# Two-layer graph attention: the second layer's accumulator banks alternate, its sums are read in one piece, its tanh moves four chunks down

**Profiler page.** The page is one execution under the profiler, slowest core; times in us unless marked ns, Lnnn a source line. Parts: engine busy times, 40 slices in busy tenths (PEclk is TensorE's granted clock), DMA queues, the critical chain, the costliest instruction groups (busy, mean ns, idle before and its releaser), DMA issues.

```text
span 1478.2 us, 52948 instructions
## 1 busy us (share of the span) xinstructions
PE 1196.6 (81%) x20824; PEld 1159.8 (78%) x20824; DVE 1342.5 (91%) x2154; ACT 1225.8 (83%) x1882; POOL 46.1 (3%) x56
## 2 busy tenths in 40 slices
PE   2719898888898988888888544988888887979795
PEld 2609888888898988888888533988888887979795
DVE  7889999999999999999999688988888888888886
ACT  2168999999999999999999336988878889797974
POOL 0000000000000000000000000000000000000000
PEclk9569898999998989999999776999999999999998
DMA  8949999999999999999982110000000101010000
GB/s 248 384 138 374 378 379 374 378 385 376 385 363 391 377 372 381 377 378 393 376 334 52 26 38 2 2 17 10 22 30 4 30 3 31 3 31 2 16 2 23
DMA packets 97419, 291.42 MB, mean 197 GB/s; under 512 B 26512, under 2 KB 26640, under 8 KB 97296
## 3 DMA queue, kind: packets, MB, share of 16 engines
q1 hardware_dynamic: 94480, 281.19, 51.3%
q0 software_dynamic: 2816, 8.39, 1.9%
HBM read 285.25 MB, written 4.26 MB: 196 GB/s over the span
## 4 chain that ended last, share of the span: by engine, by line
DVE 30%; PE 28%; issue 18%; ACT 14%; DMA 8%; DVEq 1%; ACTq 0%; SPq 0%; POOL 0%; PEldq 0%; POOLq 0%
PE psum L1175 26%; ACT toggle L538 12%; DMA stage<-in_adj_dram 8%; DVE work L900 7%; DVE natural L679 7%; DVE work L936 5%; DVE toggle L931 5%; PE psum L1068 1%; DVE toggle L913 1%; DVE work L787 1%; ACT stage L551 1%; PE psum L1156 1%; DVE parts_g L794 1%; ACT sums L551 0%; DVE tmp L959 0%
## 5 line engine op out<-in xcount | busy, mean ns | idle before, releaser
L1175 PE MATMUL psum<-parts_d,toggle 128*128 128x130 f16 x8192 | 1013.9, 226 | 56.0 <-DVE work L936 55.1
L1175 PE MATMUL psum<-parts_g,work 128*128 128x130 f16 x8192 | 1013.6, 225 | 0.0
L1175 PEld LDWEIGHTS psum<-parts_d,toggle 128*128 128x128 fp8e4 x8192 | 820.5, 100 | 61.9 <-issue 61.9
L1175 PEld LDWEIGHTS psum<-parts_g,work 128*128 128x128 fp8e4 x8192 | 826.7, 101 | 7.1 <-issue 3.1
L538 ACT ACTIVATE toggle<-s_row,steep_d 128x512 uint8 (+1 forms) x1008 | 624.8, 720 | 1.0 <-issue 0.9
L538 ACT ACTIVATE toggle<-stage,steep_d 128x1024 uint8 (+1 forms) x416 | 441.0, 1146 | 41.2 <-PE psum L1175 40.4
L931 DVE TENSOR_TENSOR toggle<-work,toggle 128x1024 int32<-128x1024 int32 x256 | 311.8, 1218 | 74.6 <-ACT toggle L538 72.3
L679 DVE TENSOR_SCALAR natural<-stage 128x1024 uint8<-128x1024 int32 x512 | 335.4, 687 | 4.0 <-DMA stage<-in_adj_dram 2.7
L936 DVE TENSOR_TENSOR work<-work,toggle 128x1024 int32<-128x1024 int32 x256 | 311.4, 1216 | 1.0
L1068 PE MATMUL psum<-pack_w,natural 128*128 128x8 bf16 x4096 | 134.3, 166 | 83.0 <-DVE natural L679 72.6
L1068 PEld LDWEIGHTS psum<-pack_w,natural 128*128 128x128 fp8e4 x4096 | 124.0, 96 | 92.2 <-issue 90.9
(11 more groups left out here) (126 smaller groups left out, 415.0 us busy)
## 6 DMA issues: line engine op xcount, KB each, us to landing
stage<-in_adj_dram SPq DMA_DIRECT2D x512, 512.0 KB, 6.8
s_row<-s_scratch SPq DMA_DIRECT2D x16, 256.0 KB, 7.2
stage<-s_scratch SPq DMA_DIRECT2D x8, 512.0 KB, 3.8
toggle<-in_x_dram SPq DMA_DIRECT2D x4, 512.0 KB, 7.0
x_tile<-in_x_dram POOLq DMA_DIRECT2D x16, 128.0 KB, 5.3
x_scratch<-y_tile POOLq DMA_DIRECT2D x16, 128.0 KB, 5.9
stage<-x_scratch SPq DMA_DIRECT2D x4, 512.0 KB, 5.4
stage<-x_scratch POOLq DMA_DIRECT2D x8, 256.0 KB, 5.8
```

Source lines behind the costliest of these rows:

```text
L1175: ins = nc.tensor.matmul(psum[:, bank, COLS[third]:COLS[third + 1]], mask.bitcast(FP8), parts[e][:, t, :, :].rearrange("p k h -> p (k h)") ...
```

**Old kernel.**

| | us |
|---|---|
| median of 3 runs (lowest, highest) | 1481.57 (1481.42, 1485.49) |
| the profiled execution's own time | 1479.7 |
| its span, first to last instruction | 1478.2 |
| last matmul of the second layer's first, third and last group | 969.47, 1111.51, 1464.68 |

**Computes.**

```
h = maximum(layernorm(x), 0)
Wh = h @ W
e = leaky_relu((Wh @ a1)[:, None] + (Wh @ a2)[None, :], 0.2)
attention = softmax(where(adj > 0, e, -9e15), axis=1)
x = x + elu(attention @ Wh)
```

**Modification.** In the second layer, groups take turns in two sets of banks for the first six accumulators (tiles 0 to 2): even groups banks 0 and 1, odd ones 6 and 7 (`side`). The other ten stay in banks 2 to 5. ACT reads all 16 sums in one piece behind the signs of chunk 2. The tanh stands behind the signs of chunk 13 instead of 9; on DVE step 6 moves to chunk 11, step 5 to 14, step 7 to 15. Since `side` is fixed in the code, PE's and ACT's loops hold two groups a turn: PE makes 4 turns; ACT makes 3, with the first and the last group outside them. PE no longer waits for its last matmul at the end of a group, in either layer: ACT takes `chunk_used` of the last chunk in its stead.

```diff
-    def where(L, r, e):
-        q = 2 * r + e if L == 1 else 3 * r + e
-        return q // 3, q % 3
+    def where(L, r, e, side):
+        if L == 0:
+            return r, e
+        q = 2 * r + e
+        early = q < 3 * OWN_BANKS
+        return q // 3 + (6 if early and side else 0), q % 3
...
-            def take_sums(L, g, r0, r1):
-                if r0 == 0:
-                    act.wait_ge(sums_free, g + (L * LGROUPS[0] + 1))
-                for r in range(r0, r1):
-                    act.wait_ge(bank_done, g * GTS[L] + (L * TILES + last_in_bank(L, r) + 1))
+            def take_sums(L, g, side):
+                gt = GTS[L]
+                act.wait_ge(sums_free, g + (L * LGROUPS[0] + 1))
+                for r in range(gt):
+                    last = last_in_bank(L, r, side)
+                    if last < gt - 1:
+                        act.wait_ge(bank_done, g * (gt - 1) + (L * LGROUPS[0] * (GTS[0] - 1) + last + 1))
+                    else:
+                        act.wait_ge(chunk_used, chunk(L, g, CHUNKS[L] - 1) + (TOG + 1))
...
-                        if L == 1 and c in (1, 2):
-                            take_sums(1, g - 1, 4 * (c - 1), 4 * c)
-                        if L == 1 and c == 9:
+                        if L == 1 and c == 2:
+                            take_sums(1, g - 1, 1 - side)
+                        if L == 1 and c == 13:
                             tanh(1, g - 1)
...
-            with act.Fori(1, LGROUPS[1]) as g:
-                group(1, g, 0, False)
+            with act.Fori(0, LGROUPS[1] // 2 - 1) as h:
+                group(1, h * 2 + 1, 0, False, 1)
+                group(1, h * 2 + 2, 0, False, 0)
+            group(1, LGROUPS[1] - 1, 0, False, 1)
...
-                    if 12 <= c < 15:
-                        finish(1, g, c - 7)
+                    if c == 11:
+                        finish(1, g, 6)
+                    if c == 14:
+                        finish(1, g, 5)
+                    if c == 15:
+                        finish(1, g, 7)
...
-            for step in range(8):
+            for step in (0, 1, 2, 3, 4, 6, 5, 7):
                 finish(1, LGROUPS[1] - 1, step)
...
+                            back = 2 if bank < OWN_BANKS or bank >= 6 else 1
+                            pe.wait_ge(bank_free, g * GTS[1] + (TILES + GT - back * GTS[1] + last + 1))
...
-                    if c == CHUNKS[L] - 1:
-
-                        ins.then_inc(chunk_used, 1)
-                        pe.wait_ge(chunk_used, n + 1 + TOG)
-                        pe.sem_inc(bank_done, 1)
-                    else:
-                        ins.then_inc(chunk_used, 1)
+                    ins.then_inc(chunk_used, 1)
...
-                    with pe.Fori(0, LGROUPS[1]) as g:
-                        group(1, g, 0)
+                    with pe.Fori(0, LGROUPS[1] // 2) as h:
+                        group(1, h * 2, 0, 0)
+                        group(1, h * 2 + 1, 0, 1)
```

More of the change, by code:

```diff
@@ L76, in gat2_kernel @@
     DVE_SIGNS = (2, 1)
+    OWN_BANKS = 2
     H = F + 1
@@ L119, in chunk, with last_in_bank @@
         return g * CHUNKS[L] + (LAYER[L] + c)
-    def where(L, r, e):
-        q = 2 * r + e if L == 1 else 3 * r + e
-        return q // 3, q % 3
-    def last_in_bank(L, r):
-        bank = where(L, r, 1)[0]
-        return max(k for k in range(GTS[L]) if bank in (where(L, k, 0)[0], where(L, k, 1)[0]))
+    def where(L, r, e, side):
[4 more added lines that the diff above has]
+        return q // 3 + (6 if early and side else 0), q % 3
+    def last_in_bank(L, r, side):
+        bank = where(L, r, 1, side)[0]
+        return max(k for k in range(GTS[L]) if bank in (where(L, k, 0, side)[0], where(L, k, 1, side)[0]))
     with ExitStack() as ctx:
@@ L540, in signs @@
                 ins.then_inc(sign_ready, 1)
-            def take_sums(L, g, r0, r1):
-                if r0 == 0:
-                    act.wait_ge(sums_free, g + (L * LGROUPS[0] + 1))
-                for r in range(r0, r1):
-                    act.wait_ge(bank_done, g * GTS[L] + (L * TILES + last_in_bank(L, r) + 1))
+            def take_sums(L, g, side):
[7 more added lines that the diff above has]
+                        act.wait_ge(chunk_used, chunk(L, g, CHUNKS[L] - 1) + (TOG + 1))
                     settled(act)
                     for e in range(2):
-                        bank, third = where(L, r, e)
+                        bank, third = where(L, r, e, side)
                         ins = nc.scalar.activation(sums_of[L][:, r, PARTS * e:PARTS * (e + 1), :].rearrange("p k h -> p (k h)"),
@@ L560, in tanh, with group @@
                 nc.scalar.activation(ex_of[L][:, :, :], hneg_of[L][:, :, :], ACT.Exp).then_inc(tanh_ready, 1)
-            def group(L, g, limit, first):
+            def group(L, g, limit, first, side=0):
                 act.wait_ge(row_in, (g + (L * LGROUPS[0] + 1)) * 16)
@@ L570, in group @@
                         if L == 0 and c == 1:
-                            take_sums(0, g - 1, 0, GTS[0])
+                            take_sums(0, g - 1, 0)
                         if L == 0 and c == 5:
                             tanh(0, g - 1)
-                        if L == 1 and c in (1, 2):
-                            take_sums(1, g - 1, 4 * (c - 1), 4 * c)
-                        if L == 1 and c == 9:
+                        if L == 1 and c == 2:
+                            take_sums(1, g - 1, 1 - side)
+                        if L == 1 and c == 13:
                             tanh(1, g - 1)
@@ L588, in _ @@
             group(0, GROUPS - 1, 0, False)
-            take_sums(0, GROUPS - 1, 0, GTS[0])
+            take_sums(0, GROUPS - 1, 0)
             tanh(0, GROUPS - 1)
@@ L597, in _ @@
             group(1, 0, 0, True)
-            with act.Fori(1, LGROUPS[1]) as g:
-                group(1, g, 0, False)
-            take_sums(1, LGROUPS[1] - 1, 0, GTS[1])
+            with act.Fori(0, LGROUPS[1] // 2 - 1) as h:
+                group(1, h * 2 + 1, 0, False, 1)
+                group(1, h * 2 + 2, 0, False, 0)
+            group(1, LGROUPS[1] - 1, 0, False, 1)
+            take_sums(1, LGROUPS[1] - 1, 1)
             tanh(1, LGROUPS[1] - 1)
@@ L1141, in general, with seed_bank, group @@
                         ins.then_inc(gen_mm[L], 1)
[L1143 to L1148, removed]
-                else:
[L1150 to L1159, removed]
+            def seed_bank(L, g, r, side):
+                for e in range(2):
+                    bank, third = where(L, r, e, side)
+                    if third == 0:
+                        last = last_in_bank(L, r, side)
+                        if L == 0:
+                            pe.wait_ge(bank_free, g * GTS[0] + (r + 1))
+                            width = COLS[2]
+                        else:
+                            back = 2 if bank < OWN_BANKS or bank >= 6 else 1
+                            pe.wait_ge(bank_free, g * GTS[1] + (TILES + GT - back * GTS[1] + last + 1))
+                            width = COLS[min(3, 2 * GTS[1] - 3 * (bank if bank < 6 else bank - 6))]
+                        nc.tensor.matmul(psum[:, bank, 0:width], ones_w[:, :], seed_w[:, 0:width],
+                                         start=True, stop=False, skip_group_check=True)
+            def group(L, g, limit, side=0):
                 for c in range(CHUNKS[L]):
@@ L1168, in group @@
                         if c == 0:
-                            seed_bank(L, g, r)
+                            seed_bank(L, g, r, side)
                         for j in range(CTS[L]):
```

**Forecast.** No engine was full: some 10 us of each 71 us group were waits going round PE, DVE and ACT. Periods of 443.1 instead of 495.2 and 0.6 off the tail gave 1427.0; 1.9 to the median made 1429, range 1423 to 1435.

**Effect.** Faster: a run takes 3.7% less time than it did.

| | before | changed |
|---|---|---|
| median of 4 runs each, taken in turns (lowest, highest), us | 1482.45 (1481.42, 1485.49) | 1428.26 (1425.79, 1429.80) |
| ratio, with its 95% interval | | 0.963 [0.9609, 0.965] |
| profiled execution, us | 1479.7 | 1428.52 |
| its span, us | 1478.2 | 1427.0 |
| last matmul of the second layer's first and last group | 969.47, 1464.68 | 968.99, 1414.09 |

Of the 51.2 us between the two spans the seven periods give 50.1, the stretch up to the first group's end 0.5, and the tail 0.6. So the time came where the prediction looked for it, and almost as much (it had 52.1 and 0.6).

The account below looks back on a forecast made before the run.

Parts of the forecast that it names:

- The tanh's wait goes, and DVE is late next: Second layer: ACT's 4.83 us wait before the tanh goes; DVE then works 40.32 us without a wait, chunks 3 to 12.
- The round of 63.0 us: Second layer's period: links through DVE, PE and ACT, from signs of chunk 3 to those of the next group, sum to 63.0.
- The branch at three borders: Where PE's loop still goes back, branch and slow first chunk lose 0 to 1.7 us each; 0.7 taken.
- The banks: At group borders, alternating banks bring next to nothing; without them PE would wait about 0.7 us for bank 0.
- the wait for bank 2: At borders without a branch, PE waits about 0.5 us for ACT's reads of bank 2, at no cost.
- ACT's doubled loop at nothing: ACT's second-layer loop doubles but its branches cost 0; the other end was 3.38 us at each of two returns.
- the first layer at nothing: First layer runs at the speed of the adjacency's load, so PE's shorter wait at group ends brings 0 us.
- the tail at -0.6: After the last group, step 6 runs beside the last tanh instead of behind it: -0.6 us.
- PE's clock did not fall in the short waits: Rival, chance 0.15: short waits lower PE's clock once a group, a chunk taking 5.40 instead of 3.64 us; up to 1441.
- ACT's loop was not fetched anew: Rival, chance 0.05: ACT's longer loop is fetched anew at its returns, +7 to 10 us, about 1438.
- The tanh's wait did not come back elsewhere: Rival, chance 0.04: step 5 or signs come late at chunk 14; only borders gain, -12 to -20 us, about 1465.
- PE's longer code did not stall inside a turn: Rival, chance 0.03: PE's doubled loop waits on instruction fetches, up to +270 us; slower than before from 0.7 us each.

Follow-up runs that it names:

- the second profile: The changed kernel run once more as it is, nothing changed, for another profile: 1425.68 us, 0.963 of the kernel before.
- the run of the tanh and the steps alone: Kernel before with only the tanh behind chunk 13, steps 6, 5, 7 in chunks 11, 14, 15, and the tail's order: 1441.82 us, 0.9741.

**Why the prediction was right, and where it was off.**

The forecast was 1429 us, and the time is 1428.26. That the two agree within 1 us is in part luck. The seven periods are 2.0 us longer than the forecast's 443.1, for the branches; the first group ended 0.5 sooner; so the profiled execution took 1428.52 and not the 1427.0 of the sum. What hid this is the 1.9 us added for the way from that execution to the median, which were not there again. The bounds that the prediction names add up to 1425 and 1432; why its range is wider, 1423 to 1435, it doesn't say. The working by its own steps:

**The tanh's wait goes, and DVE is late next: right.** No wait in front of the tanh but in the tail, and DVE's stretch was 40.02 us against 40.32. By itself this part was worth 38.3 us.

**The round of 63.0 us: right.** 62.9, link by link (above). The round was confirmed from the other side too: taking two signs off DVE shortened it by 1.3 us, and reading in two pieces lengthened it by 1.0. The prediction gave the single piece no price of its own; it stood within the sum. It is worth 5.9 us.

**The branch at three borders: the mechanism right, the size too small, and its upper bound no bound.** The term was 0.7 us each, with bounds of 0 and 1.7; in the first profile it was 1.3, 2.2 and 1.2, in the second 0.8 each time. The chain was as described. Group 2's AND of chunk 7 comes 25.0 us behind the border (below), that of group 3 behind 23.7 (1119.80 less 1096.11); the prediction had 25.5 and 23.8. DVE's timeline of group 2:

```profile
1056.89 1.23 DVE L941 TENSOR_TENSOR toggle<-work,toggle 128x1024 int32<-128x1024 int32 x1 [0.69 <-ACT toggle L542]
```

The bound was made from one border. In the kernel before, PE waited at seven such borders, and 4.0 us "at most" is the shortest of these waits; the view of PE's waits has the longest (us in total, times, longest):

```profile
PE psum L1156 <- ACT stage L551: 29.3, 7, 4.5
```

In the changed kernel PE did come back sooner, as the prediction held possible. The branch starts some 1.1 us ahead of the last matmul's end (1030.83 against 1031.90), where before it started 0.3 behind it; it lasts longer, 3.7 to 4.4 us instead of 3.3 to 3.8, and the first seed comes 3.7, 3.1 and 3.3 us behind the three borders. The largest loss isn't behind the longest branch. Here are the branches at the first two of these borders, then the stretches of matmuls that ran at 1.2 GHz behind all three:

```profile
L1216 PEldq COMPARE_BRANCH  x1: 4358/4358/4358, 1030.8 to 1030.8; - x1
L1216 PEldq COMPARE_BRANCH  x1: 3718/3718/3718, 1157.9 to 1157.9; - x1
```

```profile
1035.60:1038.28 2.68, 2.68 (x21) 0.50 0.02 6
1162.08:1167.98 5.90, 5.90 (x47) 0.50 0.01 3
1290.87:1294.28 3.41, 3.41 (x32) 0.50 0.00 0
```

Behind the shortest branch, 3.72 us, PE ran 5.90 us at half clock, chunk 0 took 7.34 us instead of the bound's 6.10, and 2.2 us were lost; behind the longest, 4.36, it was 2.68 at half clock and a loss of 1.3. What counts is both together, as the prediction's chain says: PE starts chunk 4 at 20.4, 21.3 and 20.3 us behind these borders and at 19.9 behind those of the second profile, and all six losses are that time less 19.1.

**The banks: nothing, right; the wait for bank 2: there, and only once.** It was 0.67 us at the first border. At the other three PE waits 0.97 to 1.31 us for DVE's XOR of chunk 0, as DVE is the pace from then on. The prediction looked at the masks of chunk 4 and not at those of chunk 0. It cost nothing, as PE still came to chunk 4 ahead of its masks, but by little: chunk 4's first matmul starts 3.86 us behind that of chunk 3 (1109.21 to 1113.07), where a chunk takes 3.64.

**ACT's doubled loop at nothing, the first layer at nothing, the tail at -0.6: right** (the first group's end moved by 0.5 us, the tail from 13.5 to 12.9).

**The rivals.** PE's clock did not fall in the short waits: it is 1.00 in the four groups behind a border without a branch, with waits of 0.7 to 1.3 us at those borders, and 1.00 there too with the same banks for every group. ACT's loop was not fetched anew: its three branches (L606) took 0.045 us at most, and the periods are 62.9 wherever PE has no branch. The tanh's wait did not come back elsewhere. PE's longer code did not stall inside a turn: the groups inside a turn are the short ones.

**What to carry to other kernels.**

Where no engine is full, follow one round through the engines and add up its links from stretches without a wait: that sum gave the period to 0.1 us where no branch stood in it, while busy times only gave a floor. Where a term goes by a clock that falls in one group and not in the next, take it from all groups of the trace and not from one. A small instruction placed too early in an engine's stream can cost far more than its own time, for it makes the engine that runs ahead wait for the one behind it, and the lead that is lost comes back as a second wait at the next engine. When a row names a releaser, look up when that releaser ended; if it had long ended, look for a branch or for another wait of the same instruction.

**What was not expected of the hardware.**

The same branch of the changed kernel took 3.7 to 4.4 us in one execution and 3.5 to 3.9 in another. With one group a turn, in the run of the tanh and the steps alone, it took 3.5 to 4.7 within one execution:

```profile
L1212 PEldq COMPARE_BRANCH  x8: 76/3876/4670, 968.6 to 1429.0; - x8
```

Whether PE's clock falls behind a wait isn't settled by the wait. The same wait of 2.55 us ahead of chunk 12 stands in seven groups of each of three kernels. Behind it the clock fell in five groups of the kernel before, in three of the changed kernel with the tanh back behind chunk 9, and in none of the kernel before with PE's groups written out. The length of PE's wait at the group's border doesn't decide it either: in the run with the tanh back, groups 3 and 5 follow borders without a branch and have the same waits to 0.1 us, yet chunk 12 ran like this in the one and the other:

```profile
1158.20:1163.16 4.96, 4.96 (x64) 0.71 0.02 3
1294.98:1298.61 3.63, 3.63 (x65) 1.00 0.02 5
```

The prediction took the fall from one group's row for all groups. What decides it stays open; in the kernel before it was worth some 1.8 us in each group where it came.
